# Moving the 127-row tile of a graph network in two transfers, of 112 and 15 rows

## The chip, the cores and the metric

The kernel runs on one core of a Trainium2 chip. The metric is the device time of one execution in microseconds (us), lower is better. The engines are named as in the profile: PE (TensorE), DVE (VectorE), ACT (ScalarE), POOL (GpSimd) and SP (SyncE); SPq and ACTq are the instruction queues on which SP and ACT issue transfers to the 16 DMA engines of the core.

## The reference

Four graph layers follow each other, each as x = layernorm(x + layer(x, adj)), on 3327 nodes with 512 features and one 3327 x 3327 adjacency matrix of int32, about 1% of it ones:

```python
def layer0(x, adj):
    mask = (adj > 0).astype(x.dtype)
    deg = jnp.sum(mask, axis=1, keepdims=True)
    agg = mask @ x / jnp.maximum(deg, 1.0)
    combined = jnp.concatenate([x @ W_self + b_self, agg @ W_nb + b_nb], axis=-1)
    return jax.nn.relu(combined @ W_comb + b_comb)
# layer 1: attention with one head and an elu
# layers 2 and 3: attention with 8 heads of 64 features
```

The change lies in layer 0 and in the very last stage of layer 3.

## The kernel before, in words

The 3327 rows are cut into T = 26 row tiles of P = 128 rows. 3327 is not a multiple of 128, so the last tile has LAST = 127 rows. The internal arrays are padded to 26 * 128 rows; only what is read from `adj` and `x` or written to `out` has the short tile. The program is a sequence of stages. Each ends with a barrier of all engines (`end_stage`, line 155), and within a stage engines run their own instruction lists and wait for each other by semaphores. A transfer adds 16 to its semaphore when all of it has landed.

**First stage, `fold_weights` (lines 168 to 293).** PE multiplies the weights of layer 0 together (line 286) and then makes the folded bias (line 291). Beside that, SP loads the 26 tiles of x into a ring of six buffers (line 206); ACT rounds each to its high part (`round_x`, line 256) and DVE takes the low part (`cut_x`, line 230). DVE handles all 26 tiles before it adds the bias (line 242), which is the last work of the stage.

**Second stage, `aggregate` (lines 306 to 591).** For each row tile t, the 3327 columns of adjacency come in three pieces of nine tile columns (9, 9 and 8), by three transfers on SPq (`load_adj`, lines 341 to 351). There is one adjacency buffer, so piece q of tile t is loaded over piece q of tile t - 1 as soon as DVE has read that. DVE turns the adjacency into a mask, three tile columns ("a chunk") at a time (`mask_rows`, line 538), PE transposes it (line 456), ACT copies the transposed mask (line 415), POOL copies it to bytes (line 398) and PE multiplies it with the high and low parts of x (line 497). After chunk 1 of a tile, PE transposes the x rows and sums of the tile before (`turn_rows`, lines 464 and 469), and after chunk 4 it projects them (line 481); DVE finishes that tile (lines 564 to 569) and ACT stores it (line 427). For tile t, SPq runs in this order: three adjacency loads, the store of the byte mask of tile t - 2 (`store_bytes`, line 365), and the load of the x rows of tile t (`load_x`, line 359, or 356 for the last). POOL may write the bytes of tile t only after those of tile t - 2 have been stored (line 393), and ACT waits for POOL. The last tiles are written out separately: lines 346 and 356 are the 127-row transfers.

**Layers 1 to 3** work on scratch arrays with 128-row tiles throughout and keep the byte mask in SBUF.

**Last stage, `finish_heads` of layer 3 (lines 1370 to 1525).** Tile by tile, DVE divides the sums of the heads, adds the residual and normalises (line 1525), and ACT issues the store of the tile to `out` (line 1421, line 1424 for the 127 rows). ACT waits for its stores at line 1429, and then the program ends.

Of the kernel before, what the change touches and what calls it, by code (L numbers as in the profile page):

```python
# [30 lines left out]
P = 128  # L31
BANK = 512
N = 3327
T = -(-N // P)
NP = T * P
LAST = N - (T - 1) * P
D = 512
C = D // P
SLOPE = 0.2
# [128 lines left out]
def fold_weights(nc, ctx, m, x, w_self, b_self, w_nb, b_nb, w_comb, b_comb):  # L168
# [5 lines left out]
    with ExitStack() as s2:  # L174
# [9 lines left out]
        X_RING = 6  # L184
        x_in = sb("fw_x", [P, X_RING, D])
# [7 lines left out]
        x_here = [m.sem(f"fw_x_here{g}") for g in range(X_RING)]  # L193
        with nc.Block() as block:
            @block.sync
            def _(sp):
                sp.dma_start(w_in[:, 0], w_self.rearrange("(c p) n -> p c n", p=P)).then_inc(self_here, 16)
                sp.dma_start(w_in[:, 1], w_nb.rearrange("(c p) n -> p c n", p=P)).then_inc(nb_here, 16)
                for w in range(2):
                    sp.dma_start(wc[:, w], w_comb[w * D:(w + 1) * D].rearrange("(c p) n -> p c n", p=P))\  # L200
                      .then_inc(comb_here, 16)
                for t in range(T):
                    rows = min(P, N - t * P)
                    if t >= X_RING:
                        sp.wait_ge(x_cut, t - X_RING + 1)
                    sp.dma_start(x_in[0:rows, t % X_RING], x[t * P:t * P + rows]).then_inc(x_here[t % X_RING], 16)

            @block.gpsimd
            def _(pool):
# [34 lines left out]
            @block.scalar  # L244
            def _(act):
                with nc.allow_non_contiguous_dma("two small bias columns"):
                    act.dma_start(bias_col[:, 0], b_self.rearrange("(c p) -> p c", p=P)).then_inc(bias_here, 16)
                    act.dma_start(bias_col[:, 1], b_nb.rearrange("(c p) -> p c", p=P)).then_inc(bias_here, 16)
                act.dma_start(bias_comb[:], b_comb.partition_broadcast(P)).then_inc(bias_here, 16)
                for n in range(2 * C):  # L250
                    act.wait_ge(transposed, n + 1)
                    nc.scalar.activation(wT[:, n // C, n % C], pT[:, n % 2], ACT.Copy).then_inc(copied, 1)

                def round_x(t):
                    act.wait_ge(x_here[t % X_RING], t // X_RING * 16 + 16)
                    nc.scalar.activation(m.x_high[:, t], x_in[:, t % X_RING], ACT.Copy).then_inc(x_high, 1)

                for n in range(2 * C):
                    act.wait_ge(product, n + 1)
                    nc.scalar.activation(m.fold_high[:, n // C, n % C], pF[:, n % 2], ACT.Copy).then_inc(high_done, 1)  # L260
                    for t in range(3 * n, 3 * n + 3):
                        round_x(t)
                for t in range(6 * C, T):
                    round_x(t)
# [41 lines left out]
def aggregate(nc, ctx, m, x, adj):  # L306
# [4 lines left out]
    RING = 3  # L311
    PIECES = CHUNKS // RING
    WIDTH = CHUNK * P
    adj_in = sb("ag_adj", [P, CHUNKS * WIDTH], I32)
# [3 lines left out]
    x_in = sb("ag_x", [P, 2, D])  # L318
# [9 lines left out]
    adj_here = [m.sem(f"ag_adj_here{q}") for q in range(PIECES)]  # L328
    x_here, bytes_stored, y_stored = ([m.sem(f"ag_{n}{p}") for p in range(2)] for n in (
        "x_here", "bytes_stored", "y_stored"))  # L330
# [7 lines left out]
    with nc.Block() as block:  # L338
        @block.sync
        def _(sp):  # L340
            def load_adj(t, last):
                for q in range(PIECES):
                    first, cols = q * RING * WIDTH, min(RING * WIDTH, N - q * RING * WIDTH)
                    sp.wait_ge(adj_masked, t * CHUNKS + (q + 1) * RING)
                    if last:
                        sp.dma_start(adj_in[0:LAST, first:first + cols], adj[(T - 1) * P:N, first:first + cols])\
                          .then_inc(adj_here[q], 16)
                    else:
                        full = adj[0:(T - 1) * P].rearrange("(t p) j -> t p j", p=P)
                        sp.dma_start(adj_in[:, first:first + cols], full[t][:, first:first + cols])\  # L350
                          .then_inc(adj_here[q], 16)

            def load_x(t, p, last):
                sp.wait_ge(y_ready, t + 1)
                if last:
                    sp.dma_start(x_in[0:LAST, p], x[(T - 1) * P:N]).then_inc(x_here[p], 16)
                else:
                    full = x[0:(T - 1) * P].rearrange("(t p) d -> t p d", p=P)
                    sp.dma_start(x_in[:, p], full[t]).then_inc(x_here[p], 16)

            def store_bytes(t, p):
                sp.reg_add(made, made, CHUNKS)
                sp.wait_ge(cleared, 1)
                sp.wait_ge(bytes_made, made)
                sp.dma_start(m.mask_rows[t], bytes_out[:, p].rearrange("p j i -> p (j i)")).then_inc(bytes_stored[p], 16)

            made = sp.alloc_register("ag_made")
            sp.reg_mov(made, RING)
            load_adj(0, False)
            sp.wait_ge(cleared, 1)  # L370
            load_x(0, 0, False)
            load_adj(1, False)
            load_x(1, 1, False)
            with sp.Fori(0, T // 2 - 2) as pair:
                for q in range(2):
                    load_adj(pair * 2 + 2 + q, False)
                    store_bytes(pair * 2 + q, q)
                    load_x(pair * 2 + 2 + q, q, False)
            for t in range(T - 2, T):
                load_adj(t, t == T - 1)  # L380
                store_bytes(t - 2, t % 2)
                load_x(t, t % 2, t == T - 1)
            for t in range(T - 2, T):
                store_bytes(t, t % 2)
            for p in range(2):
                sp.wait_ge(bytes_stored[p], 16 * (T // 2 + 1))
# [63 lines left out]
        def _(pe):  # L450
# [6 lines left out]
                                               masked[:, c % RING, k * P:(k + 1) * P], m.identb[:])  # L457
                last.then_inc(transposed, 1)

            def turn_rows(t, p):  # L460
                pe.wait_ge(x_here[p], (t - p) * 8 + 16)
                pe.wait_ge(x_cut, t + 1)
                for c in range(C):
                    last = nc.tensor.transpose(pX[:, c * P:(c + 1) * P], x_in[:, p, c * P:(c + 1) * P], m.ident[:])
                last.then_inc(xT_made, 1)
                pe.wait_ge(scaled, t + 3)
                pe.wait_ge(g_cut, t + 1)
                for c in range(C):
                    last = nc.tensor.transpose(pG[:, c * P:(c + 1) * P], agg[:, c * P:(c + 1) * P], m.ident[:])
                last.then_inc(gT_made, 1)  # L470
# [41 lines left out]
                for q in (1, 0):  # L512
                    step(pair * 2 + 2 - q, q, 2, True)
            step(T - 1, 1, 0, True)
            turn_rows(T - 1, 1)
            project_rows(T - 1)

        @block.vector
        def _(dve):
# [8 lines left out]
                dve.sem_inc(bytes_stored[p], 16)  # L528
                dve.sem_inc(y_stored[p], 16)

            def mask_rows(t, p, c):
                cols = min(WIDTH, N - c * WIDTH)
                dve.wait_ge(transposed, t * CHUNKS + c + 1)
                if c % RING == 0:
                    dve.wait_ge(adj_here[c // RING], (t + 1) * 16)
                if c == CHUNKS - 1:
                    nc.vector.memset(masked[:, c % RING, cols:tiles_of(c) * P], 0.0)
                nc.vector.tensor_scalar(masked[:, c % RING, 0:cols], adj_in[:, c * WIDTH:c * WIDTH + cols], 0.0, 0.0,
                                        ALU.is_gt, ALU.add, accum_out=degree[:, p, c:c + 1]).then_inc(adj_masked, 1)
# [30 lines left out]

            def step(t, p, left, behind):
                for c in range(CHUNKS):
                    mask_rows(t, p, c)
                    if behind and c == 1:
                        count_rows(t - 1, 1 - p)
                    if behind and c == 2:
                        scale_rows(t - 1, 1 - p)
                    if behind and c == 4:
                        cut_rows(t - 1)
                if behind:  # L580
                    finish(t - 1, 1 - p)
# [788 lines left out]
def finish_heads(nc, ctx, m, name, H, elu, out):  # L1370
# [9 lines left out]
    x_in = sb("x_in", [P, 2, D])  # L1380
# [8 lines left out]
    with nc.Block() as block:  # L1389
# [16 lines left out]
        def _(act):  # L1406
            def step(t, p, left):
# [12 lines left out]
                if left:  # L1420
                    act.dma_start(out[0:(T - 1) * P].rearrange("(t p) d -> t p d", p=P)[t],
                                  x_out[:, p]).then_inc(stored[p], 16)
                else:
                    act.dma_start(out[(T - 1) * P:N], x_out[0:LAST, p]).then_inc(stored[p], 16)

            if out is not None:
                each_tile(act, step)
                for p in range(2):
                    act.wait_ge(stored[p], 16 * (T // 2 + 1))
                return  # L1430

            def store_y(t, p):
# [164 lines left out]
```

## Time and profile before

| | before |
|---|---|
| median of 3 runs (lowest, highest) | 3727.99 us (3727.64, 3731.81) |
| the profiled execution's own time | 3730.32 us |
| its span, first to last instruction | 3728.4 us |
| PE busy | 3241.5 us (87%) |
| DVE busy | 2505.5 us (67%) |
| ACT busy | 2046.1 us (55%) |
| POOL busy | 242.1 us (6%) |
| DMA | 280.44 MB, mean 75 GB/s |
| mean granted TensorE clock | 0.935 of full speed |

The busy shares are averages over stages with different limits. The granted clock is 1.00 at the upper of its two levels (2.4 GHz) and 0.50 at the lower (1.2 GHz). In a table of stretches of time the DMA column is the mean busy share of the 16 DMA engines: one engine busy alone reads as 0.06.

### The profile page before, as it was taken

How to read it: one execution, taken by the hardware profiler on the slowest of the kernel's cores; microseconds unless marked ns; L12 is line 12 of the kernel's file. 1: busy time of each engine (PE TensorE's matmuls, PEld its weight loads, DVE VectorE, ACT ScalarE, POOL GpSimd, SP SyncE). 2: the span in 40 equal slices, each digit the busy share in tenths (PEclk: the TensorE clock that was granted, in tenths of full speed). 3: DMA queues.
4: the chain of work that ended last, by engine and by line, in shares of the span. 5: the costliest groups of instructions: out<-in, count | busy, mean ns of one | idle time of the engine just before them, and what ended most of it. 6: DMA issues, size and time to landing. Idle time of an engine off the chain costs nothing. (4 is left out here: it accounts for less than half of the span.)

```text
span 3728.4 us, 86166 instructions
## 1 busy us (share of the span) xinstructions
PE 3241.5 (87%) x29919; PEld 3020.5 (81%) x29919; DVE 2505.5 (67%) x5115; ACT 2046.1 (55%) x2738; POOL 242.1 (6%) x329
## 2 busy tenths in 40 slices
PE   7999995859999986999999999709699999999950
PEld 4777774659999965999999999707699999999950
DVE  3444441757777777777777766598777777776668
ACT  3222221433333355877877778435677787877831
POOL 0222220300000030000000000004000000000000
PEclk9999997989999987999999999859899999999985
DMA  5444441731121172110111010176111011110024
GB/s 170 133 125 131 130 129 41 227 115 57 50 60 50 39 213 66 36 32 23 31 33 34 23 32 27 41 215 210 42 32 35 23 34 34 32 32 23 22 73 155
DMA packets 231904, 280.44 MB, mean 75 GB/s; under 512 B 131415, under 2 KB 133521, under 8 KB 231563
## 3 DMA queue, kind: packets, MB, share of 16 engines
q1 hardware_dynamic: 192939, 207.49, 20.3%
q10 hardware_dynamic: 38624, 68.44, 4.9%
q8 instruction: 209, 3.42, 0.4%
q14 instruction: 132, 1.08, 0.1%
HBM read 182.57 MB, written 93.30 MB: 74 GB/s over the span
## 5 line engine op out<-in xcount | busy, mean ns | idle before, releaser
L1351 PE MATMUL L2a_acc<-L2a_parts,L2a_above 128*128 128x195 bf16 x5408 | 940.5, 248 | 37.4 <-DVE L2a_above L1247 27.3
L1351 PE MATMUL L3a_acc<-L3a_parts,L3a_above 128*128 128x195 bf16 x5408 | 942.3, 248 | 35.0 <-DVE L3a_above L1247 32.8
L1353 PE MATMUL L3a_acc<-L3a_parts,L3a_below 128*128 128x195 bf16 x5408 | 942.6, 250 | 3.3 <-issue 3.3
L1353 PE MATMUL L2a_acc<-L2a_parts,L2a_below 128*128 128x195 bf16 x5408 | 940.6, 250 | 0.0
L1203 ACT ACTIVATE L3a_sign<-L3a_f_row,L_f 128x896 int8<-128x896 f32 (+1 forms) x832 | 746.5, 976 | 216.3 <-DVE L3a_below L1240 205.3
L1203 ACT ACTIVATE L2a_sign<-L2a_f_row,L_f 128x896 int8<-128x896 f32 (+1 forms) x832 | 746.8, 976 | 213.1 <-DVE L2a_below L1240 202.5
L1351 PEld LDWEIGHTS L3a_acc<-L3a_parts,L3a_above 128*128 128x128 fp8e4 x5408 | 534.6, 99 | 41.5 <-issue 40.8
L1351 PEld LDWEIGHTS L2a_acc<-L2a_parts,L2a_above 128*128 128x128 fp8e4 x5408 | 534.0, 99 | 40.1 <-issue 39.6
L1353 PEld LDWEIGHTS L3a_acc<-L3a_parts,L3a_below 128*128 128x128 fp8e4 x5408 | 529.0, 98 | 0.6
L1353 PEld LDWEIGHTS L2a_acc<-L2a_parts,L2a_below 128*128 128x128 fp8e4 x5408 | 528.4, 98 | 0.5
L415 ACT ACTIVATE ag_maskT<-ag_pT 128x384 fp32r<-128x384 bf16 (+1 forms) x234 | 112.4, 480 | 445.2 <-PE ag_pT L456 392.4
L1240 DVE TENSOR_TENSOR L3a_below<-L3a_sign,mask 128x448 int32<-128x448 int32 (+1 forms) x416 | 243.4, 585 | 136.5 <-PE L3a_acc L1353 131.1
L1240 DVE TENSOR_TENSOR L2a_below<-L2a_sign,mask 128x448 int32<-128x448 int32 (+1 forms) x416 | 243.5, 586 | 133.9 <-PE L2a_acc L1353 128.9
L935 ACT ACTIVATE L1a_w_high<-L1a_weights 128x256 fp32r<-128x256 f32 x338 | 140.8, 417 | 311.5 <-PE L1a_acc L993 289.9
L497 PE MATMUL ag_pA<-x_high,ag_maskT 128*128 128x512 f32 x676 | 290.8, 430 | 18.2 <-ACT ag_maskT L415 18.2
L497 PE MATMUL ag_pA<-x_low,ag_maskT 128*128 128x512 f32 x676 | 271.2, 401 | 0.0
L1247 DVE TENSOR_TENSOR L2a_above<-L2a_below,mask 128x448 int32<-128x448 int32 (+1 forms) x416 | 240.5, 585 | 0.0
L1247 DVE TENSOR_TENSOR L3a_above<-L3a_below,mask 128x448 int32<-128x448 int32 (+1 forms) x416 | 240.5, 585 | 0.0
L991 PE MATMUL L1a_acc<-L1a_V_high,L1a_w_high 128*128 128x256 f32 x676 | 193.9, 287 | 24.7 <-ACT L1a_w_high L935 24.7
L1256 DVE TENSOR_REDUCE L3a_halves<-L3a_acc 128x130 f32<-128x390 f32 x208 | 113.2, 560 | 144.7 <-PE L3a_acc L1353 144.6
L1256 DVE TENSOR_REDUCE L2a_halves<-L2a_acc 128x130 f32<-128x390 f32 x208 | 113.2, 560 | 144.7 <-PE L2a_acc L1353 144.6
L1022 DVE SCALAR_TENSOR_TENSOR L1a_weights<-L1a_R,L_u,mask 128x256 f32<-128x256 f32 x338 | 162.7, 481 | 62.9 <-DVE L1a_w_low L1028 30.0
(270 smaller groups left out, 5000.3 us busy)
## 6 DMA issues: line engine op xcount, KB each, us to landing
ag_adj<-in_adj SPq DMA_DIRECT2D x50, 576.0 KB
ag_adj<-in_adj SPq DMA_DIRECT2D x25, 511.5 KB
mask_scratch<-ag_bytes SPq DMA_DIRECT2D x26, 416.0 KB, 6.0
mask<-mask_scratch SPq DMA_DIRECT2D x13, 832.0 KB, 6.0
L2a_f_row<-r_scratch SPq DMA_DIRECT2D x16, 448.0 KB
L3a_f_row<-r_scratch SPq DMA_DIRECT2D x16, 448.0 KB
L2f_sums<-sums_scratch SPq DMA_DIRECT2D x26, 260.0 KB
L3f_sums<-sums_scratch SPq DMA_DIRECT2D x26, 260.0 KB
```

What stands on the lines that cost most here:

```text
L415: nc.scalar.activation(maskT[:, c % RING, 0:k].rearrange("p c i -> p (c i)"), pT[:, c % RING, 0:k * P], ACT.Copy, scale=MARK).then_inc(mas ...
L497: last = nc.tensor.matmul(pA[:, p], maskT[:, c % RING, k], values[:, j], start=j == 0 and part == 0, stop=j == T - 1 and part == 1)
L935: nc.scalar.activation(w_high[:, j % 2], weights[:, j % 2], ACT.Copy).then_inc(high_ready, 1)
L991: nc.tensor.matmul(acc[:, cp, i, 0, 0:HALF], w, values[:, j, 0:HALF], start=starts, stop=ends)
L1022: v.scalar_tensor_tensor(out=tiles(weights[:, j % 2]), in0=tiles(R[:, cp]), scalar=m.u[:, 0, j:j + 1], in1=m.mask[:, bass.ts(c, 2), j], op ...
L1203: nc.scalar.activation(sign[:, (k * PAIRS + jp) % S_RING, i, 0:cnt * P // 4].bitcast(I8), f1_row[:, k % 2, 0:cnt * P], ACT.Sign, bias=m.f2 ...
L1240: v.tensor_tensor(tiles(below[:, at % W_RING], cnt), tiles(sign[:, at % S_RING], cnt), neighbours(t0, cnt, jp), ALU.bitwise_and).then_inc( ...
L1247: v.tensor_tensor(tiles(above[:, at], cnt), tiles(below[:, at], cnt), neighbours(t0, cnt, jp), ALU.bitwise_xor).then_inc(above_made, 1)
L1256: v.tensor_reduce(halves[:, i], both.rearrange("p s (q e) -> p s e q", q=3), AX, ALU.add).then_inc(evacuated, 1)
L1351: nc.tensor.matmul(acc[:, r % 8, 0:COLS], high[:, slot, j % 2, i * P:(i + 1) * P], parts[:, hp, j, 0], start=j == 0, stop=False)
L1353: last = nc.tensor.matmul(acc[:, r % 8, 256:256 + COLS], low[:, slot, j % 2, i * P:(i + 1) * P], parts[:, hp, j, 1], start=False, stop=j = ...
```

## The change

Each transfer of the last row tile from `adj` or `x` or to `out` is issued as two transfers: rows 0 to 111 and rows 112 to 126. There are six such transfers: x in the first stage, three pieces of adjacency and x in the second, and the output at the end. Both parts add 16 to the same semaphore, so each wait for the last tile asks for 16 more. No arithmetic changes.

```diff
@@ -34,6 +34,8 @@
 T = -(-N // P)
 NP = T * P
 LAST = N - (T - 1) * P
+
+LAST_ROWS = ((0, LAST // 16 * 16), (LAST // 16 * 16, LAST % 16))
 D = 512
 C = D // P
 SLOPE = 0.2
@@ -200,10 +202,11 @@
                     sp.dma_start(wc[:, w], w_comb[w * D:(w + 1) * D].rearrange("(c p) n -> p c n", p=P))\
                       .then_inc(comb_here, 16)
                 for t in range(T):
-                    rows = min(P, N - t * P)
                     if t >= X_RING:
                         sp.wait_ge(x_cut, t - X_RING + 1)
-                    sp.dma_start(x_in[0:rows, t % X_RING], x[t * P:t * P + rows]).then_inc(x_here[t % X_RING], 16)
+                    for first, rows in LAST_ROWS if t == T - 1 else ((0, P),):
+                        sp.dma_start(x_in[first:first + rows, t % X_RING], x[t * P + first:t * P + first + rows])\
+                          .then_inc(x_here[t % X_RING], 16)
 
             @block.gpsimd
             def _(pool):
@@ -252,7 +255,7 @@
                     nc.scalar.activation(wT[:, n // C, n % C], pT[:, n % 2], ACT.Copy).then_inc(copied, 1)
 
                 def round_x(t):
-                    act.wait_ge(x_here[t % X_RING], t // X_RING * 16 + 16)
+                    act.wait_ge(x_here[t % X_RING], t // X_RING * 16 + (32 if t == T - 1 else 16))
                     nc.scalar.activation(m.x_high[:, t], x_in[:, t % X_RING], ACT.Copy).then_inc(x_high, 1)
 
                 for n in range(2 * C):
@@ -343,8 +346,10 @@
                     first, cols = q * RING * WIDTH, min(RING * WIDTH, N - q * RING * WIDTH)
                     sp.wait_ge(adj_masked, t * CHUNKS + (q + 1) * RING)
                     if last:
-                        sp.dma_start(adj_in[0:LAST, first:first + cols], adj[(T - 1) * P:N, first:first + cols])\
-                          .then_inc(adj_here[q], 16)
+                        for top, rows in LAST_ROWS:
+                            sp.dma_start(adj_in[top:top + rows, first:first + cols],
+                                         adj[(T - 1) * P + top:(T - 1) * P + top + rows, first:first + cols])\
+                              .then_inc(adj_here[q], 16)
                     else:
                         full = adj[0:(T - 1) * P].rearrange("(t p) j -> t p j", p=P)
                         sp.dma_start(adj_in[:, first:first + cols], full[t][:, first:first + cols])\
@@ -353,7 +358,9 @@
             def load_x(t, p, last):
                 sp.wait_ge(y_ready, t + 1)
                 if last:
-                    sp.dma_start(x_in[0:LAST, p], x[(T - 1) * P:N]).then_inc(x_here[p], 16)
+                    for first, rows in LAST_ROWS:
+                        sp.dma_start(x_in[first:first + rows, p], x[(T - 1) * P + first:(T - 1) * P + first + rows])\
+                          .then_inc(x_here[p], 16)
                 else:
                     full = x[0:(T - 1) * P].rearrange("(t p) d -> t p d", p=P)
                     sp.dma_start(x_in[:, p], full[t]).then_inc(x_here[p], 16)
@@ -457,8 +464,8 @@
                                                masked[:, c % RING, k * P:(k + 1) * P], m.identb[:])
                 last.then_inc(transposed, 1)
 
-            def turn_rows(t, p):
-                pe.wait_ge(x_here[p], (t - p) * 8 + 16)
+            def turn_rows(t, p, last=False):
+                pe.wait_ge(x_here[p], (t - p) * 8 + (32 if last else 16))
                 pe.wait_ge(x_cut, t + 1)
                 for c in range(C):
                     last = nc.tensor.transpose(pX[:, c * P:(c + 1) * P], x_in[:, p, c * P:(c + 1) * P], m.ident[:])
@@ -512,7 +519,7 @@
                 for q in (1, 0):
                     step(pair * 2 + 2 - q, q, 2, True)
             step(T - 1, 1, 0, True)
-            turn_rows(T - 1, 1)
+            turn_rows(T - 1, 1, True)
             project_rows(T - 1)
 
         @block.vector
@@ -528,11 +535,11 @@
                 dve.sem_inc(bytes_stored[p], 16)
                 dve.sem_inc(y_stored[p], 16)
 
-            def mask_rows(t, p, c):
+            def mask_rows(t, p, c, left):
                 cols = min(WIDTH, N - c * WIDTH)
                 dve.wait_ge(transposed, t * CHUNKS + c + 1)
                 if c % RING == 0:
-                    dve.wait_ge(adj_here[c // RING], (t + 1) * 16)
+                    dve.wait_ge(adj_here[c // RING], (t + 1) * 16 + (0 if left else 16))
                 if c == CHUNKS - 1:
                     nc.vector.memset(masked[:, c % RING, cols:tiles_of(c) * P], 0.0)
                 nc.vector.tensor_scalar(masked[:, c % RING, 0:cols], adj_in[:, c * WIDTH:c * WIDTH + cols], 0.0, 0.0,
@@ -570,7 +577,7 @@
 
             def step(t, p, left, behind):
                 for c in range(CHUNKS):
-                    mask_rows(t, p, c)
+                    mask_rows(t, p, c, left)
                     if behind and c == 1:
                         count_rows(t - 1, 1 - p)
                     if behind and c == 2:
@@ -1421,12 +1428,14 @@
                     act.dma_start(out[0:(T - 1) * P].rearrange("(t p) d -> t p d", p=P)[t],
                                   x_out[:, p]).then_inc(stored[p], 16)
                 else:
-                    act.dma_start(out[(T - 1) * P:N], x_out[0:LAST, p]).then_inc(stored[p], 16)
+                    for first, rows in LAST_ROWS:
+                        act.dma_start(out[(T - 1) * P + first:(T - 1) * P + first + rows],
+                                      x_out[first:first + rows, p]).then_inc(stored[p], 16)
 
             if out is not None:
                 each_tile(act, step)
                 for p in range(2):
-                    act.wait_ge(stored[p], 16 * (T // 2 + 1))
+                    act.wait_ge(stored[p], 16 * (T // 2 + 1 + p))
                 return
 
             def store_y(t, p):
```

## Rows read from the trace of the kernel before

**Rows 1.** Transfers of the short tile: line, issues, KB each

```profile
ag_adj<-in_adj SPq DMA_DIRECT2D x2, 571.5 KB
...
fw_x<-in_x SPq DMA_DIRECT2D x1, 254.0 KB
...
out<-L3f_x_out ACTq DMA_DIRECT2D x1, 254.0 KB
```

**Rows 2.** Timeline (start us, us), the last two output stores

```profile
3711.70 0.35 ACTq L1421 DMA_DIRECT2D out<-L3f_x_out  x1
...
3714.89 0.51 ACTq L1424 DMA_DIRECT2D out<-L3f_x_out  x1
```

**Rows 3.** Stretches after the 127-row store: us, ACT busy, PEclk, DMA share, GB/s

```profile
3720.00:3726.00 6.00, 0.00 (x0) 0.50 0.07 26
...
3727.00:3727.50 0.50, 0.00 (x0) 0.50 0.01 4
```

**Rows 4.** Stretches after the 128-row store before it

```profile
3712.70:3713.20 0.50, 0.00 (x0) 0.50 1.02 385
...
3713.70:3714.20 0.50, 0.20 (x1) 0.50 0.00 0
```

**Rows 5.** Timeline of the first stage's end

```profile
48.25 7.03 PE L291 MATMUL pB<-wc,bias_wide 128*128 128x512 f32 x16
...
48.95 2.18 ACT L256 ACTIVATE x_high<-fw_x 128x512 fp32r<-128x512 f32 x4
...
60.19 0.63 ACT L256 ACTIVATE x_high<-fw_x 128x512 fp32r<-128x512 f32 x1 [9.06 <-DMA fw_x<-in_x]
...
61.46 0.69 DVE L242 TENSOR_TENSOR fold_bias<-pB,bias_comb 128x512 f32<-128x512 f32 x1
```

**Rows 6.** Stretches of one adjacency tile: us, PE, PEld, DVE, ACT, POOL busy, PEclk, DMA share

```profile
554.81:575.35 20.54, 20.54 (x111) 15.68 (x111) 8.81 (x29) 5.30 (x11) 4.93 (x9) 1.00 0.12 43
...
575.35:642.04 66.69, 27.43 (x112) 20.03 (x111) 9.76 (x33) 5.19 (x11) 4.76 (x9) 0.69 0.10 40
```

**Rows 7.** Groups of instructions, 575.35 to 642.04 us: busy, mean ns, idle before, releaser

```profile
L497 PE MATMUL ag_pA<-x_high,ag_maskT 128*128 128x512 f32 x26 | 14.6, 562 | 18.0 <-ACT ag_maskT L415 18.0
...
L398 POOL CAST ag_bytes<-ag_maskT 128x384 uint8<-128x384 f32 (+1 forms) x9 | 4.8, 549 | 61.9 <-DMA mask_scratch<-ag_bytes 49.8 <-ACT ag_maskT L415 12.1
...
L456 PE MATMUL ag_pT<-identb,ag_masked 128*128 128x128 bf16 x27 | 4.1, 270 | 21.2 <-DVE ag_masked L538 21.2
```

**Rows 8.** Timeline of SP and DVE around the last adjacency tile

```profile
557.17 25.19 SPq L346 DMA_DIRECT2D ag_adj<-in_adj  x3
...
582.52 22.63 SPq L365 DMA_DIRECT2D mask_scratch<-ag_bytes  x1
...
583.05 0.55 DVE L538 TENSOR_SCALAR_CACHE_REDUCE ag_masked<-ag_adj 128x384 bf16<-128x384 int32 x1 [8.52 <-DMA ag_adj<-in_adj]
```

**Rows 9.** Timeline of SP one tile earlier

```profile
536.48 9.47 SPq L350 DMA_DIRECT2D ag_adj<-in_adj  x3
546.12 0.35 SPq L365 DMA_DIRECT2D mask_scratch<-ag_bytes  x1
```

**Rows 10.** Timeline across the barrier after the second stage

```profile
654.93 0.35 ACTq L427 DMA_DIRECT2D y_scratch<-ag_y  x1
...
658.01 0.52 POOL L680 MEMSET L1p_h_sum<- 128x512 f32 x1 [14.73 <-POOLq L155]
```

**Rows 11.** Two 104-row stores: the issues (ns min/median/max) and a stretch after them

```profile
L674 SPq DMA_DIRECT2D r_scratch<-L2p_rT x2: 360/364/369, 1423.6 to 1424.0; - x2
...
1424.60:1424.80 0.20, 0.50 0.67 174
```

**Rows 12.** Issue to landing, us: the x tiles of stage one; the mask stores

```profile
DMA to landing us min/median/max: 2.5/3.4/13.6
...
DMA to landing us min/median/max: 2.4/6.0/43.7
```

**Rows 13.** The second stage's first tile: us, PE busy, PEclk, DMA share

```profile
67.90:82.40 14.50, 14.27 (x66) 0.81 0.56 183
```

## The prediction, made before the changed kernel was run

> **What bounds the kernel now.** The busy shares name PE (87%), but the change touches six transfers, so I read them first: the list of DMA issues for their sizes, and then, at each of the three places, the timeline and the busy table of short stretches for what the engines did while the transfer ran.
>
> The six carry 127 rows each, 254 to 571.5 KB [rows 1]. The last one shows the trouble best, since nothing runs beside it. The 127-row output store is issued at 3714.89 [rows 2], and for the next 12 us the DMA share stands at 0.06 to 0.07, some 26 GB/s, until it fades just after 3727.0 [rows 3]. With 16 engines, one alone reads as 1/16 = 0.0625. So one engine carries all 127 rows. The store before it, 128 rows, is issued at 3711.70, runs at a share of 1.02 and 385 GB/s, and is gone by 3713.7 [rows 2, 4]. Same bytes but for one row, 12.3 us against under 2.
>
> At the end of the first stage, ACT has rounded 25 tiles by 51.13 and then sits idle 9.06 us for the last x tile; PE's last bias product ends at 48.25 + 7.03 = 55.28, but DVE adds the bias only at 61.46 [rows 5].
>
> In the second stage PE sets the pace: a tile takes 20.54 us with PE busy for all of it. The last stretch of the same length of work takes 66.69 us, with PE busy 27.43 at a mean clock of 0.69 [rows 6]. The idle time of PE in it has two releasers: 21.2 us end with DVE's mask, and DVE had waited for adjacency; 18.0 us end with ACT, which waits for POOL, which waited 49.8 us for a mask store [rows 7]. That second wait is the same trouble at one remove: SPq needed 25.19 us to get the three adjacency loads issued, so the store of tile 23's bytes, queued behind them, was issued at 582.52 and not done issuing until 605.15 [rows 8]; one tile earlier the three issues took 9.47 us and the store 0.35 [rows 9].
>
> **The change, part by part.** All of it rests on one thing: that 112 rows, and 15 rows, use many DMA engines. No row shows either count. The nearest rows are two stores of 104 rows: within 1 us of their issue they reach a share of 0.67, 174 GB/s, so at least 11 engines at once [rows 11]. 128 rows give 16 engines, 127 give one. 112 lies between 104 and 128 and I take it as spread wide. The bounds are one engine (the rival below) and all 16.
> The Trainium skill, page "DMA: Bandwidth & Descriptors", section "Why a DMA increments its semaphore by 16 and not by 1", says that a transfer uses the largest number of engines up to 16 that divides its row count: 16 for 112, 15 for 15, one for 127. The trace agrees for 128 and 127; by this rule the sum below would be the same.
>
> *First stage.* The last load is issued at about 47.6; by the median of its kind it lands 3.4 us later [rows 12], near 51.0, and the 15 rows, issued one issue (0.35) later, near 51.4. ACT is free at 51.13, so rounding and the low part are over near 52.7, and DVE adds the bias when PE ends, at 55.28 + 0.05. Gain: 61.46 - 55.33 = 6.1 us. What is late next is PE's bias product; the cover of the new loads is 2.6 us thick, so that even with a landing of 6.0, as the mask stores have [rows 12], the bias add would hardly move.
>
> *Second stage.* Adjacency piece 0 of the last tile is issued at 557.17 [rows 8]. DVE is ready for it at 583.05 - 8.52 = 574.5 [rows 8], 17 us later, so even a load several times as slow as the 3.4 us of rows 12 arrives in time; pieces 1 and 2 have more room, since they are read a third and two thirds of a 20.54 us tile later still. SPq then stores the mask at about 567, as one tile earlier (the first adjacency issue plus 9.6 [rows 9]), which with a landing of 6.0 [rows 12] is 573; POOL wants to write over that buffer near 578. The three extra issues cost SPq 3 x 0.35 = 1 us, with 5 us of slack; the extra x issue another 0.35, and these x rows are not wanted for 20 us. So both of PE's waits go, and with them the low clock that followed them, and the last tile runs like those before: gain 66.69 - 20.54 = 46.15 us [rows 6]. That is 21.2 + 18.0 of idle and 27.43 - 20.54 = 6.9 of matmuls at the lower clock. What follows the last tile (projection, y store, barrier) is unchanged.
>
> *The end.* The short store's data ends at about 3727.1, and the program at 3728.4, 1.3 later. A 128-row store's data ends by 2.0 us after its issue [rows 2, 4]. With two issues (0.35 to 0.5 each, since the short one took 0.51 [rows 2]) the end comes at 3714.89 + 0.4 + 2.0 + 1.3 = 3718.6 at the latest. The barrier after the second stage gives the other estimate: last store issued at 654.93, next stage working at 658.01, 3.1 us [rows 10], so 3714.89 + 0.4 + 3.1 = 3718.4. Gain 10.0 us, between 9.3 and 10.3.
>
> *TensorE's clock at the start of stage two.* PE idles there from 55.28 [rows 5] to 67.9, 12.6 us, and the granted clock is 0.81 over the first tile [rows 13]: at the lower level for part of it, at the upper for the rest. With the first stage 6.1 us shorter the idle is 6.5. Before the last adjacency tile PE idled a little less than DVE's wait of 8.52 us [rows 8], and there the clock did fall to the lower level (the mean of 0.69 in rows 6), so I take no gain. The bounds: if it never fell, 0.19 of 14.5 us is 2.8 gained; if the low stretch fell wholly on work for a little longer, 1 lost.
>
> *Cost.* Six issues more, each about 0.35 us on SPq or ACTq, hidden but for the last (counted). The added amounts in the waits cost nothing.
>
> **Sum:** 6.1 + 46.15 + 10.0 = 62.3 us off the profiled execution's 3730.3, giving 3668.0. The median of the runs shown, 3728.0, lies 2.3 lower, so the forecast is **3665.7 us**, 1.7% less.
>
> **The rivals.**
> *The mask store still holds PE.* The adjacency loads spread, but POOL still waits for tile 23's bytes, because that store lands late. Then the 18.0 us [rows 7] stay and the result is 3684. For it: the longest mask store took 43.7 us to land [rows 12]. Against: that one was queued behind the one-engine loads [rows 8], and the ones before it never held PE, which was busy in all of its 20.54 us. 3%.
>
> *The change does nothing.* If the engine count went by whole 128-row tiles, both parts would stay on one engine and move the same bytes: 3728. For it: only 128-row transfers show a full share. Against: rows 11. 2%.
> The Trainium skill, same page, section "Rules for kernel authors", speaks against splitting rows over two transfers: halves share the engines and one takes as long as both, so use one 128-partition transfer; that would give this same "nothing". Here the trace differs, as the one transfer that the halves replace is itself on one engine [rows 3].
>
> *Slower.* Both parts stay on one engine and each pays its own landing, since the second can't be announced before the first is through. Each of six extra transfers then adds the shortest landing seen, 2.5 us [rows 12], to a path that already waits on them: 6 x 2.5 = 15, so 3743. It decides from three of the six on (7.5 us). It needs the share at 0.06 after the change as well. 2%.
>
> *Only the 15 rows on one engine.* 15/127 of 12.3 us is 1.5 us, out of reach of PE in both loading stages and 1 us late at the end: 3667. It is inside the range, and stands in the forecast's chance.
>
> **How the numbers follow.** The forecast has 92%, the rivals 3, 2 and 2, the last 1% is for a failure that I don't see. The forecast's own range: the end is good to 0.7, the clock from -2.8 to +1, the tile to 1, and the runs of before lie 4 us apart (3727.6 to 3731.8), so a median may sit 2 or 3 us to either side. That gives 3661.5 to 3670.5, which holds nearly nine tenths of 92%, so some 80% in all; the rivals stay outside. A measurement of this kernel tells about 0.2%, 7.5 us, from no change. Faster by more: 92 + 3 + 1 = 96%; within: 2%; slower: 2%.
>
> **What would show it.** Right: after the last output store a share well over 0.5 for under 1 us, and the span ending some 3.5 us after the issue; DVE's bias add near 55.3; every stretch of 20.54 us in the second stage alike, up to the last, and no adjacency wait in it; SPq's six issues near 0.35 us each in place of one of 16 us; a granted clock of 1.00 through the last adjacency tile. Wrong: a share of 0.06 anywhere after those issues; POOL waiting for a mask store; or any stage from layer 1 on changing its length by more than the 4 us that the runs differ by.

## The result, and the profile after

The changed kernel takes 3667.26 us (median of 4, 3664.24 to 3670.36), the kernel before 3728.4 us (median of 4, the three of the table above and one more, 3727.64 to 3731.81). The ratio is 0.9834, with a 95% interval of 0.9817 to 0.9851: 61 us less, between 56 and 68. The forecast was 3665.7 us in a range of 3661.5 to 3670.5.

The profiled execution of the changed kernel took 3664.24 us with a span of 3662.4, the fastest of its four. Its span is 66.0 us shorter than that of before: the one before lies 1.9 us above its median and this one 3.0 below its own, so the pair shows 4.9 us more than the medians do. Where they went, stage by stage (the starts of the issues named, in us):

| | before | after | difference |
|---|---|---|---|
| start to the second stage's first adjacency load | 63.04 | 56.53 | -6.5 |
| from there to the stage's last y store | 591.9 | 546.0 | -45.8 |
| from there to the last output store | 3060.0 | 3056.4 | -3.6 |
| from there to the end | 13.5 | 3.45 | -10.1 |

Line numbers of the changed kernel are up to 9 higher than those of before.

**The end.** Stretches after the short store's two issues (us, ACT busy, PEclk, DMA share, GB/s), which answer to [rows 3]:

```profile
3658.90:3659.60 0.70, 0.00 (x0) 0.50 0.00 0
3659.60:3660.10 0.50, 0.00 (x0) 0.50 0.55 152
3660.10:3660.60 0.50, 0.00 (x0) 0.50 0.96 303
3660.60:3661.10 0.50, 0.00 (x0) 0.50 0.20 66
3661.10:3662.40 1.30, 0.00 (x0) 0.50 0.00 0
```

In place of 12 us at a share of 0.06 to 0.07 there is data for 1.1 us (3659.8 to 3660.9), at a share of up to 0.96, much as for 128 rows (1.02 [rows 4]). From the end of the data to the end of the span it is 1.5 us, and 1.3 before.

**The first stage.** Its timeline, which answers to [rows 5]:

```profile
47.87 7.03 PE L294 MATMUL pB<-wc,bias_wide 128*128 128x512 f32 x16
...
48.56 2.69 ACT L259 ACTIVATE x_high<-fw_x 128x512 fp32r<-128x512 f32 x5
...
54.94 0.69 DVE L245 TENSOR_TENSOR fold_bias<-pB,bias_comb 128x512 f32<-128x512 f32 x1 [2.54 <-PE pB L294]
...
56.53 1.30 SPq L355 DMA_DIRECT2D ag_adj<-in_adj  x3
```

ACT rounds the last five tiles in one run, with no wait for the 26th, and DVE now waits 2.54 us for PE's bias product. PE's product is what ends the stage, as the prediction said.

**The second stage.** Stretches of the last two adjacency tiles, with columns as in [rows 6]; the second answers to the 66.69 us one there:

```profile
548.64:569.18 20.54, 20.54 (x111) 15.69 (x110) 8.97 (x30) 5.30 (x11) 4.95 (x9) 1.00 0.45 136
569.18:589.72 20.54, 20.54 (x111) 15.69 (x110) 9.44 (x33) 5.30 (x11) 4.95 (x9) 1.00 0.10 38
```

The last tile is like any other. The timeline of SP shows why, beside [rows 8] and [rows 9]:

```profile
551.01 9.77 SPq L350 DMA_DIRECT2D ag_adj<-in_adj  x6
560.95 0.37 SPq L372 DMA_DIRECT2D mask_scratch<-ag_bytes  x1
567.55 0.80 SPq L362 DMA_DIRECT2D ag_x<-in_x  x2
```

The six issues are spread over 9.77 us. Each of them takes 0.31 to 0.45 us; the rest is waiting for DVE to free the buffer, piece by piece. The mask store is issued at once behind them. That is as one tile earlier in the kernel before (9.47 and 0.35 us [rows 9]), in place of 25.19 and 22.63 us [rows 8]. No engine waits for a transfer any more in this stretch.

### The profile page after: what moved, and what is told of

Its sections match the earlier page's. It is cut to its first block and busy times, and to the rows that moved or that the text cites. A ratio compares the mean times of both kernels' runs of the same rounds, so it can differ in the third digit from the quotient of the medians.

```text
span 3662.4 us, 86172 instructions
## 1 busy us (share of the span) xinstructions
PE 3229.3 (88%) x29919; PEld 3013.5 (82%) x29919; DVE 2505.4 (68%) x5115; ACT 2046.3 (56%) x2738; POOL 242.4 (7%) x329
## 5 line engine op out<-in xcount | busy, mean ns | idle before, releaser
L1029 DVE SCALAR_TENSOR_TENSOR L1a_weights<-L1a_R,L_u,mask 128x256 f32<-128x256 f32 x338 | 162.7, 481 | 62.4 <-DVE L1a_w_low L1035 30.0
```

What stands on the lines that cost most here:

```text
L1029: v.scalar_tensor_tensor(out=tiles(weights[:, j % 2]), in0=tiles(R[:, cp]), scalar=m.u[:, 0, j:j + 1], in1=m.mask[:, bass.ts(c, 2), j], op ...
```

## The experiments

The kernel before ran beside each group of runs; its medians there were 3728.55 us (first four experiments) and 3729.06 us (last four; its executions there took 3725.4 to 3733.1). Each experiment says against which kernel its diff is made. Three kernels have one execution each, and what they show is read from their timelines.

### Only the adjacency

```diff
-                        sp.dma_start(adj_in[0:LAST, first:first + cols], adj[(T - 1) * P:N, first:first + cols])\
-                          .then_inc(adj_here[q], 16)
+                        for top, rows in LAST_ROWS:
+                            sp.dma_start(adj_in[top:top + rows, first:first + cols],
+                                         adj[(T - 1) * P + top:(T - 1) * P + top + rows, first:first + cols])\
+                              .then_inc(adj_here[q], 16)
```

(against the kernel before; not shown: the wait for adjacency in `mask_rows`, as in the change. The other three transfers stay whole.)

> Only the three adjacency loads of the last tile are split; x in both stages and the output stay one transfer of 127 rows. My theory: the whole second-stage gain comes from these three, the mask store's wait being a consequence of them, and the one-engine load of x in the second stage (about 12 us) is hidden: stage two loses 46 us, the time is 3682, and POOL waits for no mask store. Rival 'the mask store is held on its own account': 18 us of PE's waiting stay, 3700. Rival 'the x load of the second stage holds part of it': DVE or PE waits for x at the end of the last tile and the time is some 3688.

Measured: 3685.83 us, ratio 0.9885 (0.9869 to 0.9902), 42.7 us less (37 to 49). The last tile, and the issues on SP:

```profile
575.85:596.39 20.54, 20.54 (x111) 1.00 0.12 47
```

```profile
557.69 9.77 SPq L348 DMA_DIRECT2D ag_adj<-in_adj  x6
567.62 0.37 SPq L368 DMA_DIRECT2D mask_scratch<-ag_bytes  x1
574.23 0.23 SPq L359 DMA_DIRECT2D ag_x<-in_x  x1
```

(the first fence: us, PE busy, PEclk, DMA share, GB/s). The last tile takes 20.54 us with the x load still whole, and POOL waits for no mask store. No engine waits for the x load either. So the three adjacency loads carry the stage's gain, and no gain from the x load can be seen: the stage gives 45.1 us of the 46 expected. The rival of the x load (3688) is too near to the measured 3685.83 to fall by the time, but it needs a wait for x, and there is none. The time is 3.8 us above what I had written. Part of that is seen in the tail of the stage, where PE projects the last tile:

```profile
602.08 1.47 PE L484 MATMUL ag_pO<-fold_high,ag_xT_high 128*128 128x512 f32 x4 [1.46 <-issue]
603.35 1.91 PE L484 MATMUL ag_pO<-fold_low,ag_xT_high 128*128 128x512 f32 x4
605.05 1.60 PE L484 MATMUL ag_pO<-fold_high,ag_xT_low 128*128 128x512 f32 x4
606.49 1.09 PE L484 MATMUL ag_pO<-fold_high,ag_gT_high 128*128 128x512 f32 x4
```

A group of four matmuls took up to 1.91 us in place of 1.09. The granted clock was 0.60 from 602 to 606 us, so part of these ran at the lower level, and DVE's wait for this product was 7.5 us where it is 5.9 in the changed kernel: 1.6 us. Another 1.1 us lie in the first stage, which this kernel doesn't change (first adjacency load at 64.11 in place of 63.04); the cause of that is not shown.

### Only the first stage's x

```diff
-                    sp.dma_start(x_in[0:rows, t % X_RING], x[t * P:t * P + rows]).then_inc(x_here[t % X_RING], 16)
+                    for first, rows in LAST_ROWS if t == T - 1 else ((0, P),):
+                        sp.dma_start(x_in[first:first + rows, t % X_RING], x[t * P + first:t * P + first + rows])\
+                          .then_inc(x_here[t % X_RING], 16)
```

(against the kernel before; not shown: ACT's wait in `round_x`, as in the change)

> Only the last x load of the first stage is split. My theory: DVE's bias add moves from 61.5 to 55 and the second stage begins 6.5 us earlier, all of which stays: 3722. Rival 'the gap is given back': the second stage's first tile is slower by as much as TensorE's granted clock stays low for longer, or its first adjacency is no sooner there: 3727 or more.

Measured: 3723.55 us, ratio 0.9985 (0.9976 to 0.9995), 5.0 us less in the medians. The bias add starts at 55.97 and ends a wait for PE. The second stage begins 5.5 us sooner than in the kernel before, where I had 6.5, and runs from 57.6 to its last y store at 648.9, 591.3 us against 591.9 before. So the gap is not given back, and the rival (3727 or more) falls.

### Only the output

```diff
-                    act.dma_start(out[(T - 1) * P:N], x_out[0:LAST, p]).then_inc(stored[p], 16)
+                    for first, rows in LAST_ROWS:
+                        act.dma_start(out[(T - 1) * P + first:(T - 1) * P + first + rows],
+                                      x_out[first:first + rows, p]).then_inc(stored[p], 16)
```

(against the kernel before; not shown: ACT's wait for its stores, as in the change)

> Only the last output store is split. My theory: the span ends 3.5 us after that store's first issue in place of 13.5: 3718. Rival 'the end of the program has a fixed cost that stores don't set': less than 3 us gained, 3725 or more.

Measured: 3719.74 us, ratio 0.9977 (0.9967 to 0.9987), 8.8 us less. The store is issued at 3715.0 and the span ends at 3718.3, 3.3 us later, so the rival of a fixed cost at the end (3725 or more) falls. Its second issue is the slower one, since it starts 0.4 us after the first (the instruction's ns are min/median/max):

```profile
L1426 ACTq DMA_DIRECT2D out<-L3f_x_out x2: 358/524/690, 3715.0 to 3715.4; - x2
```

The three parts add up to 56.5 us in the medians, with 61 for all of them together; the intervals are some 6, 4 and 4 us wide to either side, so they agree.

### Other row counts: 113 and 14

```diff
-LAST_ROWS = ((0, LAST // 16 * 16), (LAST // 16 * 16, LAST % 16))
+LAST_ROWS = ((0, 113), (113, 14))
```

(against the changed kernel)

> All six transfers are split, but at 113 and 14 rows. My theory (the row count decides how many engines a transfer gets, and 113 has no divisor up to 16 but 1): 113 rows stay on one engine with a DMA share of 0.06, the transfers are 11% shorter, so 7 us are gained in stage two and 1 us at each end: 3719, and the end is 12 us after the issue. Rival 'two transfers side by side are what helps, whatever their row counts': 3667, as with 112 and 15.

Measured: 3720.79 us, ratio 0.9976 (0.9966 to 0.9985), 7.8 us less. After the output store (columns as above):

```profile
3707.60:3708.60 1.00, 0.00 (x0) 0.50 0.18 43
...
3710.00:3716.00 6.00, 0.00 (x0) 0.50 0.06 25
...
3717.50:3718.00 0.50, 0.00 (x0) 0.50 0.06 25
3718.00:3718.50 0.50, 0.00 (x0) 0.50 0.00 0
```

For the first microsecond the 14 rows add to the share, and then one engine works alone for some 10 us. By the stages of the profiled execution the gain was 7.2 us in the second, where I had 7, 0.9 at the end, where I had 1, and 0.3 in the first, where I had 1; an untouched first stage differed by 1.1 between two executions, so the last is not a reading. The same number of transfers as in the change, nearly the same rows in each, and seven eighths of the gain are gone. That settles the first thing on which the forecast rested: it is the row count, not the splitting.

### Other row counts: 106 and 115

```diff
+FIRST_X_ROWS = ((0, 106), (106, 21))
+OUT_ROWS = ((0, 115), (115, 12))
```

(against the changed kernel; not shown: the first is used for the first stage's x, the second for the output, and 112 and 15 stay elsewhere)

> As the changed kernel, but the first stage's x is split at 106 and 21 rows, and the output at 115 and 12. My theory: the engine count is the largest divisor of the row count up to 16, so 106 rows get 2 engines (a DMA share of 0.12; 217 KB at 53 GB/s, 4.1 us, still in time for PE's bias product) and 115 rows get 5 (a share near 0.31; 235 KB at 132 GB/s, 1.8 us), and the span ends some 4.7 us after the last store's issue, 1.2 later than with 112 and 15: 3668. Rival 'only powers of two count': 115 rows stay on one engine, the share is 0.06 and the end is 12 us after the issue: 3676.

Measured, in one execution: 3668.53 us. Stretches in the first stage, behind the 21 rows' part (PEclk, DMA share, GB/s), then after the output store:

```profile
50.00:51.00 1.00, 1.00 0.13 49
51.00:52.00 1.00, 1.00 0.13 49
52.00:53.00 1.00, 1.00 0.14 53
53.00:53.50 0.50, 1.00 0.12 45
```

```profile
3662.60:3663.10 0.50, 0.00 (x0) 0.50 0.27 70
3663.10:3663.60 0.50, 0.00 (x0) 0.50 0.42 106
3663.60:3664.10 0.50, 0.00 (x0) 0.50 0.34 107
3664.10:3664.60 0.50, 0.00 (x0) 0.50 0.43 131
3664.60:3665.10 0.50, 0.00 (x0) 0.50 0.27 102
```

106 = 2 x 53 rows run at 2/16 = 0.125 or little more. 115 = 5 x 23 rows run near 5/16 = 0.31, with the 12 rows on top; one engine would be 0.06. The rate says the same: 131 GB/s in the fourth stretch is five times the 26 GB/s of one engine [rows 3]. Powers of two alone would leave 115 on one, and they don't. The span ends 4.8 us after the issue, as worked out (4.7). That 106 rows would still be in time for PE's bias product did not come true: ACT waits 3.62 us for them and rounds the last tile at 54.24, and the bias add begins at 55.51, 0.6 later than in the changed kernel. Two engines are just too few there.

### The mask store ahead of the adjacency

```diff
             for t in range(T - 2, T):
-                load_adj(t, t == T - 1)
-                store_bytes(t - 2, t % 2)
+                if t == T - 1:
+                    store_bytes(t - 2, t % 2)
+                    load_adj(t, True)
+                else:
+                    load_adj(t, False)
+                    store_bytes(t - 2, t % 2)
                 load_x(t, t % 2, t == T - 1)
```

(against the kernel before, all six transfers whole)

> The kernel before, all transfers of 127 rows, but in the last tile the store of tile 23's byte mask is issued ahead of the three adjacency loads. My theory: PE's 18 us of waiting for ACT and POOL come from that store standing behind the loads on SPq and on their one engine; with the store first they go, PE projects and multiplies while the third adjacency piece is still on its way (landing near 621), and 13 to 17 us are gained: 3714. The 8.5 and 18.7 us for which DVE waits for adjacency stay. Rival 'the third adjacency piece would hold PE as long anyway': under 4 us gained, 3725 or more.

Measured: 3723.4 us, ratio 0.9982 (0.9972 to 0.9991), 5.7 us less in the medians. My expectation of 13 to 17 us failed. The waits of the stage's end (engine, line, waited for, us, times, longest), and DVE's timeline:

```profile
DVE ag_masked L542 <- DMA ag_adj<-in_adj: 43.6, 3, 18.7
PE ag_pT L460 <- DVE ag_masked L542: 29.9, 3, 14.7
...
PE ag_pX L468 <- DMA ag_x<-in_x: 2.0, 1, 2.0
```

```profile
606.78 0.55 DVE L542 TENSOR_SCALAR_CACHE_REDUCE ag_masked<-ag_adj 128x384 bf16<-128x384 int32 x1 [18.67 <-DMA ag_adj<-in_adj]
...
626.58 0.55 DVE L542 TENSOR_SCALAR_CACHE_REDUCE ag_masked<-ag_adj 128x384 bf16<-128x384 int32 x1 [15.88 <-DMA ag_adj<-in_adj]
```

PE's 18.0 us for ACT and POOL [rows 7] are gone, but the third adjacency piece, which in the kernel before never showed as a wait, now does: DVE stands 15.88 us for it, until 626.58. I had it landing near 621. Pieces two and three were 22.5 and 19.8 us behind the ones before them, 26 GB/s on the one engine, and the first came 26.4 us after its issue. The x load, issued behind them, is late in its turn, and PE's transposes of the x rows wait 2.0 us for it. So PE's idle time falls from 39.2 us (21.2 and 18.0) only to 31.9 (29.9 and 2.0), which is 7.3 us; the stage became 6.8 us shorter.

### The output from GpSimd

```diff
+        @block.gpsimd
+        def _(pool):
+            if out is not None:
+                pool.wait_ge(normal, T)
+                pool.dma_start(out[(T - 1) * P:N], x_out[0:LAST, 1]).then_inc(last_stored, 16)
...
-                else:
-                    act.dma_start(out[(T - 1) * P:N], x_out[0:LAST, p]).then_inc(stored[p], 16)
...
+                act.wait_ge(last_stored, 16)
```

(against the kernel before; not shown: the new semaphore, and ACT's wait for one store less)

> The kernel before, with the 127-row output store left whole but issued from GpSimd in place of ACT; nothing else changed. Theory A (a row count of 127 gives one engine whoever issues it): a share of 0.06 and the end 13 us or more after DVE's last instruction, 3729. Theory B (the count of engines depends on who issues, and from GpSimd 127 rows are dealt out 8 to an engine): the share rises over 0.5 for about 1 us and the end comes 4 to 5 us after DVE's last instruction, 3719. The Trainium skill, page DMA: Bandwidth & Descriptors, section Why a DMA increments its semaphore by 16 and not by 1, holds with B; I give B 70%.

Measured, in one execution: 3718.62 us. POOL's issue and the stretches behind it:

```profile
3712.79 0.87 POOL L1410 DMA_DIRECT2D out<-L3f_x_out  x1 [1096.67 <-DVEq L1390]
```

```profile
3714.10:3714.60 0.50, 0.00 (x0) 0.50 1.01 197
3714.60:3715.10 0.50, 0.00 (x0) 0.50 0.67 205
3715.10:3715.60 0.50, 0.00 (x0) 0.50 0.31 119
3715.60:3716.80 1.20, 0.00 (x0) 0.50 0.00 0
```

127 rows in one transfer, and a share of 1.01. So one engine is not the lot of 127 rows but of 127 rows issued from ACT or SP. From DVE's last instruction (3711.93 + 0.55) to the end it is 4.3 us, against 13.5 before and 3.5 with the change: the issue alone takes 0.87 us, and the data starts 1.7 us after DVE's last instruction, where it starts 0.9 us after it in the changed kernel.

### The output from two queues

```diff
-                    for first, rows in LAST_ROWS:
-                        act.dma_start(out[(T - 1) * P + first:(T - 1) * P + first + rows],
-                                      x_out[first:first + rows, p]).then_inc(stored[p], 16)
+                    act.dma_start(out[(T - 1) * P:(T - 1) * P + 112], x_out[0:112, p]).then_inc(stored[p], 16)
...
+            if out is not None:
+                sp.wait_ge(normal, T)
+                sp.dma_start(out[(T - 1) * P + 112:N], x_out[112:LAST, 1]).then_inc(stored[1], 16)
```

(against the changed kernel)

> As the changed kernel, but the output's 15 rows are issued from SP while ACT issues the 112. My theory: the second issue no longer stands behind the first (0.36 us), so the span ends 3.1 us after the issue in place of 3.45; less than the runs of one kernel differ by, so only the timeline can show it: 3667. Rival 'two queues at the same time get in each other's way': 3.5 us or more.

Measured, in one execution: 3666.03 us. Issues at 3660.78 and 3660.79, end at 3664.1: 3.3 us, between what I had (3.1) and what the rival had (3.5), against 3.45 in the changed kernel. It is no loss and no gain that the runs could show, so neither expectation is decided. No kernel tried was shown to be faster than the changed one.

## Why the prediction was right, point by point

**One engine carries 127 rows; 112 and 15 spread.** Right. For the 112 rows it is shown by the share of 0.96 after the change. The 15 rows could have been on one engine without leaving the range (the prediction's last rival). Their issue starts at 3659.31 and lasts 0.69 us; the data of the first part starts 0.9 us after its own issue, and all data is through by 3660.9. If the second part's data starts no sooner after its issue, its 31 KB had some 0.7 us, where one engine at 26 GB/s would need 1.2 (an estimate). The nearest count shows it directly: in the run with 113 and 14 rows, where one engine carries the 113, the 14 rows lift the share for a moment to 0.40, some six engines at once:

```profile
3708.20:3708.40 0.20, 0.00 (x0) 0.50 0.40 102
```

That 112 lies between 104 and 128 was a weak reason, though, and it was luck that it did no harm: 106 and 113 lie there too, and they get two engines and one. What fits every count tried is the largest divisor of the row count up to 16, as the runs with 113, 106 and 115 show. The Trainium skill (page "DMA: Bandwidth & Descriptors", section "Why a DMA increments its semaphore by 16 and not by 1") had the rule; the traces agree with it at 127, 113, 106, 115 and 112 rows (shares of 0.06, 0.06, 0.13, about 0.3 and 0.96). Its section "Rules for kernel authors" speaks against two transfers for two halves of the partitions because both halves use all 16 engines; here the single transfer had one engine, and the split gained 61 us.

**First stage, 6.1 us.** Measured 6.5. The bias add is where PE sets it; PE's product itself ended 0.4 sooner in this execution, which is no part of the change.

**Second stage, 46.15 us.** Right to the hundredth for the tile: 66.69 to 20.54. The number was read off the tile before, so it shows that the last tile became an ordinary one. The whole stage gave 45.8; the 0.4 us between them are those of the next point.

**TensorE's clock at the start of stage two: nothing gained, at most 1 us lost.** 0.4 lost. The first tile of before and of after, from its first transpose to the start of its last chunk's (us, PE busy, PEclk, DMA share, GB/s):

```profile
67.96:82.40 14.44, 14.27 (x66) 0.81 0.56 182
```

```profile
61.40:76.24 14.84, 14.67 (x67) 0.79 0.55 177
```

PE had idled 6.5 us in place of 12.7, and the tile still ran partly at the lower level.

**The end, 10.0 us.** 10.1 measured; 3.45 us from issue to end, 3.5 forecast. The second issue took 0.69 us and not the 0.35 to 0.5 put in for it, and the end came no later for that.

**The median.** 61 us less, 62.3 forecast. In the pair of profiled executions the three parts gave 62.4 (6.5, 45.8 and 10.1), and the other 3.6 of the 66.0 lie in layers 1 to 3, which the change doesn't touch. The prediction had called more than 4 us there a sign of being wrong, so this is near its limit. From the last y store of stage two to the last output store, the three kernels with all six transfers on several engines took 3056.4 (the change), 3058.2 (two queues) and 3059.1 us (106 and 115). The kernel before and the five others that end with a store from ACT took 3059.0 to 3060.0. Layers 1 to 3 are the same code in all nine. So 2.7 of the 3.6 us lie between executions that share the change, and are no effect of it; that 1 to 2 us are one is not excluded. TensorE's clock differs with it. At the third of the short dips in layer 3, in the kernel before, in the changed kernel and in that with two queues (us, PE busy, PEclk, DMA share, GB/s):

```profile
3358.00:3370.00 12.00, 9.28 (x77) 0.72 0.09 19
```

```profile
3305.00:3313.00 8.00, 6.69 (x63) 0.79 0.13 29
```

```profile
3303.00:3315.00 12.00, 8.69 (x68) 0.72 0.08 19
```

The lower level holds for about 6.7 us there in the kernel before and in that with two queues (0.28 x 12 / 0.5), and for 3.4 in the changed kernel (0.21 x 8 / 0.5). As the kernel with two queues has the change too, the shorter dip belongs to the execution. Why one execution's dips are longer was not tried.

**What the waits are worth one by one.** "The mask store still holds PE" was priced at 18.0 us, the idle time that the groups put down to ACT and POOL. That price is for adjacency that is fast and a store that is late, and no run has this pair, so it is not tested. The opposite pair was run: with the store ahead while the adjacency stayed slow, the gain was 5.7 us and not the 13 to 17 that I had expected of the same 18.0. The third adjacency piece stood behind that wait, ready to take its place. In the forecast this did no harm, because the change takes away the common cause of both, and there the whole 66.69 - 20.54 was the right price. As the gain from removing that one wait, the 18.0 of the rows misled.

## What to carry to other kernels

Look at the DMA share after a lone transfer: a share that stays at 0.06 on a core with 16 engines means one engine, and a row count that is prime or has only large divisors (127, 113) is the likely reason when SP or ACT issues it; cut it so that the large part is a multiple of 16. Where one engine's line holds several transfers, the waits that the profile names one by one have a common cause, and the price of removing that cause is the stage's length against a normal one, while the price of removing a single named wait is bounded by whatever stands behind it unseen. A slow transfer is worth the time until the next thing that would be late: all but 3.5 us at the end of the program, where nothing else runs (10.1 us gained), 6.5 us at the end of the first stage, where PE's bias product comes next, and nothing that could be seen for the x load in the second stage.

## What the runs showed of the hardware that was not expected

- From GpSimd, one transfer of 127 rows reached a share of 1.01 and was through 2.6 us after its issue, with data moving for 1.2 of them; from ACT it took 12.2 us from its issue, at 0.06 to 0.07. This was seen for the output store alone.
- The first issue of a split store took 0.36 us and the second, of 15 rows, 0.69; a 127-row one took 0.51, a 128-row one 0.35, all from ACT. It doesn't go by the row count alone: from SP, two of the 127-row adjacency loads took 0.24 and 0.26 us to issue.
- A slow transfer on SPq stops the queue itself: the third adjacency issue of before is an instruction of 16 us, and with parts of 113 and 14 rows, three of the six on one engine, the issues lasted 47.44 us in all:

```profile
556.36 47.44 SPq L350 DMA_DIRECT2D ag_adj<-in_adj  x6
603.97 0.76 SPq L372 DMA_DIRECT2D mask_scratch<-ag_bytes  x1
```

- TensorE's clock fell once in the tail of the second stage (adjacency only) after PE had been busy without a break through a tile of 20.54 us and 3 us more, and then had two gaps of 0.5 and 1.5 us. In the changed kernel the same tail, with the same two gaps, ran at the upper level. Why is not shown.
